# A transformer tower on one core: the order of loads, clears and small products before the first row is changed

**Profiler page.** The page is one execution under the profiler, slowest core; times in us unless marked ns, Lnnn a source line. Parts: engine busy times, 40 slices in busy tenths (PEclk is TensorE's granted clock), DMA queues, the critical chain, the costliest instruction groups (busy, mean ns, idle before and its releaser), DMA issues. The chain is left out here.

```text
span 1064.5 us, 29468 instructions
## 1 busy us (share of the span) xinstructions
PE 1000.5 (94%) x10088; PEld 820.6 (77%) x10088; DVE 862.9 (81%) x1971; ACT 748.2 (70%) x1838; POOL 185.5 (17%) x322
## 2 busy tenths in 40 slices
PE   3699999999999999999999999689999999999997
PEld 2477777777777777777777777468888888888886
DVE  4688888888888888888888887268888888888886
ACT  1167777777777777777777777447777777777775
POOL 3123222232232232232231221100000000000000
PEclk8599999999999999999999999779999999999999
DMA  3422322322322322322322321101111111111111
GB/s 74 117 60 74 86 61 77 85 58 80 86 56 79 88 58 75 90 58 73 93 58 73 85 66 34 34 4 49 49 50 45 48 47 51 50 47 47 47 51 40
DMA packets 115240, 66.57 MB, mean 63 GB/s; under 512 B 74680, under 2 KB 113856, under 8 KB 115100
## 3 DMA queue, kind: packets, MB, share of 16 engines
q1 hardware_dynamic: 115100, 64.68, 22.5%
HBM read 16.90 MB, written 16.38 MB: 31 GB/s over the span
## 5 line engine op out<-in xcount | busy, mean ns | idle before, releaser
L721 DVE TENSOR_REDUCE mx<-ps_s 125x2 f32<-125x500 f32 x512 | 332.9, 672 | 88.7 <-PE ps_s L885 86.4
L565 ACT ACTIVATE pt<-ps_st 125x500 f32<-125x500 f32 x512 | 296.7, 596 | 91.3 <-PE ps_st L912 89.4
L1120 ACT ACTIVATE hid<-ps_h,b_sel 128x250 f32<-128x250 f32 x512 | 198.2, 470 | 60.1 <-PE ps_h L1260 60.1
L910 PE MATMUL ps_st<-stacks 100*125 100x250 bf16 x1024 | 232.9, 280 | 1.9 <-DMA stacks<-mxt 1.3
L885 PE MATMUL ps_s<-stacks 96*125 96x250 bf16 x1024 | 200.5, 278 | 15.8 <-DVE mx L721 10.7
L912 PE MATMUL ps_st<-bf_consts 125*125 125x125 bf16 x1024 | 198.2, 219 | 0.0
L1260 PE MATMUL ps_h<-xt_all,ws 128*128 128x250 bf16 x1536 | 186.9, 271 | 0.0
L1270 PE MATMUL ps_e<-hid_h,ws 128*128 128x250 bf16 x1024 | 185.2, 270 | 0.1
L910 PEld LDWEIGHTS ps_st<-stacks 100*125 100x125 bf16 x1024 | 139.9, 137 | 29.9 <-ACT pt L565 21.7
L1260 PEld LDWEIGHTS ps_h<-xt_all,ws 128*128 x1536 | 149.9, 98 | 16.1 <-issue 0.2
L1193 DVE TENSOR_TENSOR hid_l<-hid,hid_h 128x1000 bf16<-128x1000 f32 x128 | 153.7, 1201 | 4.4
(11 more groups left out here) (172 smaller groups left out, 1354.2 us busy)
## 6 DMA issues: line engine op xcount, KB each, us to landing
stacks<-parts SPq DMA_DIRECT2D x384, 62.5 KB, 2.6
h_rows<-h_all SPq DMA_DIRECT2D x64, 125.0 KB
h_ring<-h_rows SPq DMA_DIRECT2D x64, 125.0 KB
out_h<-out_sb SPq DMA_DIRECT2D x64, 125.0 KB
wf<-in_w SPq DMA_DIRECT2D x16, 256.0 KB, 3.4
xq_rows<-xq SPq DMA_DIRECT2D x48, 62.5 KB
xe_rows<-xe SPq DMA_DIRECT2D x48, 62.5 KB, 2.5
x_raw<-in_x SPq DMA_DIRECT2D x16, 125.0 KB, 3.3
```

Source lines behind the costliest of these rows:

```text
L565: act.activation(pt[0:P, h, :, :].rearrange("p a t -> p (a t)"), ps_st[h % 2][0:P, 0:NT * T], ACT.Exp, scale=LAMBDA).then_inc(s_exp, 1)
L721: dve.tensor_reduce(mx[0:P, h * NT:(h + 1) * NT], ps_s[h % 2][0:P, 0:NT * T].rearrange("p (a t) -> p a t", a=NT), AX_X, ALU.max).then_inc( ...
L910: pe.matmul(dst, head(1, row, h, ROWS_ALL, t * P, P), head(0, row, h, ROWS_ALL, 0, T), start=True, stop=True)
L1120: last = act.activation(hid[:, k, c, :], ps_h[2 * k + half][:, j * T:(j + 1) * T], ACT.Gelu, bias=b1_sel[:, c, k, b:b + 1])
```

**Old kernel.**

| what | value |
|---|---|
| time, median of 3 | 1066.88 us (1066.85 to 1067.02) |
| profiled execution | 1066.26 us, its span 1064.5 us |
| TensorE busy (matmul) | 1000.5 us, 94% |
| VectorE busy | 862.9 us, 81% |
| ScalarE busy | 748.2 us, 70% |
| GpSimd busy | 185.5 us, 17% |
| granted clock, mean | 0.971 |

**Computes.**

```python
x_diff = concat([0, xt[:, 1:] - xt[:, :-1]])
x_emb = einsum('btc,dc->btd', x_diff, W_ve) + b_ve
x_smooth = (ewma(x_emb) + flip(ewma(flip(x_emb)))) * 0.5
h = einsum('btd,ed->bte', x_smooth, W_lin) + b_lin
h = h + attention(layernorm(h), w_qkv, w_out, b_out)   # softmax(q k^T / 4 + bias), 8 heads
h = h + experts(layernorm(h), ...)                     # 8 experts, the 2 best gates per row
```

**Modification.**

- The biases, the identity and the float constants are loaded by ScalarE's queue instead of SyncE's; the bf16 constants and constant rows are issued right behind w_qkv.
- Of the constant rows of `stacks` only partitions 96 to 99 come by DMA, for all four slots in one transfer with a broadcast source; partitions 0 to 95 are cleared by VectorE (slot 0), ScalarE (slot 1) and GpSimd (slots 2 and 3).
- TensorE does the spread product and the variance before the two products with w_qkv; ScalarE widens the deviation between the copies of these two products.
- VectorE does the scans of the first group after the centred embedding, and the spread terms before the copy into the fourth part of `w_raw`.
- The split of the weights into bf16 parts and their stacking are done in two halves: q and k first, then v and the embedding. The first q/k product waits for the first half of `w_in`, the first v product for the second.

```diff
-    rows = np.stack([np.tile(qrows, (1, NH)), np.tile(krows, (1, NH))], axis=1)[ROWS_DOT:ROWS_ALL]
+    rows = np.stack([np.tile(qrows, (1, NH)), np.tile(krows, (1, NH))], axis=1)[ROWS_MAX:ROWS_ALL]
     return (np.ascontiguousarray(np.concatenate(tables, axis=1)),
             bf16_pairs(np.concatenate([ident, diag.reshape(D, -1)], axis=1)),
-            bf16_pairs(rows.reshape(ROWS_ALL - ROWS_DOT, -1)), bf16_pairs(np.repeat(parts[ROWS_X:ROWS_IN, 3:], 2 * U * T, axis=1)))
+            bf16_pairs(rows.reshape(ROWS_ALL - ROWS_MAX, -1)), bf16_pairs(np.repeat(parts[ROWS_X:ROWS_IN, 3:], 2 * U * T, axis=1)))
...
 class Row:
...
         s_const, s_ident, s_x = sem("consts_loaded"), sem("identity_loaded"), sem("x_loaded")
-        s_w, s_b = sem("embedding_weights_loaded"), sem("embedding_biases_loaded")
-        s_rows, s_bf = [sem(f"stack_rows_loaded{i}") for i in range(RING)], sem("bf16_consts_loaded")
+        s_w, s_b, s_bl = sem("embedding_weights_loaded"), sem("embedding_bias_loaded"), sem("linear_bias_loaded")
+        s_rows, s_bf = sem("stack_rows_loaded"), sem("bf16_consts_loaded")
+        s_clear = [sem(f"stack_cleared{i}") for i in range(RING)]
         s_ones, s_wq = sem("ones_loaded"), sem("qkv_weights_loaded")
...
         s_wf, s_ws = sem("expert_weights_loaded"), sem("expert_weights_split")
...
         s_wd, s_wr = sem("weights_by_vector"), sem("router_weights")
-        s_wv, s_wo = sem("weights_ready"), sem("other_weights_loaded")
+        s_wv, s_wo, s_wi = sem("weights_ready"), sem("other_weights_loaded"), sem("stacked_weights")
...
         s_ends = sem("x_ends")
...
+        def to_clear(r):
+            return stacks[0:ROWS_MAX, r, :, :, :].rearrange("p w h t -> p (w h t)").bitcast(F32)
+
...
             return a.rearrange("p (o d) -> p o d", o=1).broadcast_to([a.shape[0], n, a.shape[1]])
...
                          W_ve.rearrange("d (o c) -> d o c", o=1).broadcast_to([D, U, C])).then_inc(s_w, 16)
...
             sp.dma_start(x_raw[:], x_group(0)).then_inc(s_x, 16)
-            sp.dma_start(b_ve_col[:], b_ve.rearrange("(d o) -> d o", o=1)).then_inc(s_b, 16)
-            sp.dma_start(b_lin_row[:], b_lin.partition_broadcast(D)).then_inc(s_b, 16)
-            sp.dma_start(identf[:], consts[:, 0:D]).then_inc(s_ident, 16)
-            sp.dma_start(const, consts[:, D:]).then_inc(s_const, 16)
-            sp.dma_start(own[:], consts[:, 2 * D:2 * D + U]).then_inc(s_const, 16)
             sp.dma_start(w_qkv[:], w_qkv_T).then_inc(s_wq, 16)
             sp.dma_start(b_out_row[:], b_out.partition_broadcast(D)).then_inc(s_wq, 16)
+            sp.dma_start(stacks[ROWS_MAX:ROWS_ALL, :, :, :, :].rearrange("p r w h t -> p r (w h t)").bitcast(F32),
+                         stack_rows.rearrange("p (o n) -> p o n", o=1).broadcast_to(
+                             [ROWS_ALL - ROWS_MAX, RING, NH * T])).then_inc(s_rows, 16)
+            sp.dma_start(bf_consts[:].bitcast(F32), consts16).then_inc(s_bf, 16)
+            sp.dma_start(xe_rows[ROWS_X:ROWS_IN, :, :, :].rearrange("p a u t -> p (a u t)").bitcast(F32),
+                         ones_rows).then_inc(s_ones, 16)
...
                 sp.dma_start(stacks[ROW_M:ROW_M + 2, row.slot, 0, :, :].rearrange("r h (t p) -> r (h t) p", t=NT),
...
-            def fill(r):
-                sp.dma_start(stacks[ROWS_DOT:ROWS_ALL, r, :, :, :].rearrange("p w h t -> p (w h t)").bitcast(F32),
-                             stack_rows).then_inc(s_rows[r], 16)
-
...
                 sp.wait_ge(s_qkh, row.count())
+                if not row.after(RING):
+                    sp.wait_ge(s_clear[row.slot], 1)
                 for which, to, part in ((0, 1, 1), (0, 2, 1), (1, 0, 2), (1, 1, 2)):
...
                                  parts[:, part, :]).then_inc(s_stack[row.slot], 16)
...
             sp.dma_start(w_out[:], w_out_T).then_inc(s_wo, 16)
...
             sp.dma_start(wrf[:, 1:1 + E], gate_w).then_inc(s_wo, 16)
-            fill(0)
-            sp.dma_start(bf_consts[:].bitcast(F32), consts16).then_inc(s_bf, 16)
-            sp.dma_start(xe_rows[ROWS_X:ROWS_IN, :, :, :].rearrange("p a u t -> p (a u t)").bitcast(F32),
-                         ones_rows).then_inc(s_ones, 16)
             normed_rows(0)
-            for r in range(1, RING):
-                fill(r)
...
                 here, new, nxt, done = (i.plus(k) for k in (5, 3, 1, -2))
...
             pool.wait_ge(s_pv, 5)
...
             both_averages(0)
+            pool.memset(to_clear(2), 0.0).then_inc(s_clear[2], 1)
             deviation_of_inputs(0)
...
             parts_of_x(0)
+            pool.memset(to_clear(3), 0.0).then_inc(s_clear[3], 1)
             for e in range(E):
...
             last.then_inc(s_pv, 1)
...
         def _(act):
+            act.dma_start(b_ve_col[:], b_ve.rearrange("(d o) -> d o", o=1)).then_inc(s_b, 16)
+            act.dma_start(b_lin_row[:], b_lin.partition_broadcast(D)).then_inc(s_bl, 16)
+            act.dma_start(identf[:], consts[:, 0:D]).then_inc(s_ident, 16)
+            act.dma_start(const, consts[:, D:]).then_inc(s_const, 16)
+            act.dma_start(own[:], consts[:, 2 * D:2 * D + U]).then_inc(s_const, 16)
             act.wait_ge(s_prep, 1)
             act.activation(warm[:], keep[:], ACT.Exp)
+            act.wait_ge(s_pv, 2)
+            act.copy(to_clear(1), zero[0:ROWS_MAX, :].broadcast_to([ROWS_MAX, NH * T])).then_inc(s_clear[1], 1)
...
             act.wait_ge(s_pw, 5)
...
             act.copy(w_raw[0:ROWS_X, 1:3, :].rearrange("p a d -> p (a d)"), ps_tail[0:ROWS_X, D:3 * D]).then_inc(s_wv, 1)
+            rstd_wide(0)
             act.wait_ge(s_pw, 6)
...
             act.copy(w_raw[ROWS_X:D, 1:3, :].rearrange("p a d -> p (a d)"), ps_o[ROWS_X:D, D:3 * D]).then_inc(s_wv, 1)
-            rstd_wide(0)
             normed_high(0)
...
                 dve.tensor_tensor(xh[:], xs[:], wide(ps_in[:, 0:T]), ALU.mult).then_inc(s_xh, 1)
...
             dve.memset(b_ve_wide[:], 0.0).then_inc(s_prep, 1)
+            dve.memset(to_clear(0), 0.0).then_inc(s_clear[0], 1)
             dve.wait_ge(s_prep, 4)
-            dve.wait_ge(s_b, 16 * 2)
+            dve.wait_ge(s_b, 16)
             dve.tensor_scalar(b_ve_wide[:], b_ve_wide[:], b_ve_col[:, 0:1], None, ALU.add).then_inc(s_wv, 1)
...
             dve.tensor_scalar(emb[:, 0, :], ps_in[:, 0:D], ALPHA / 2, None, ALU.mult).then_inc(s_wv, 1)
-            ends(0)
-            average_forward(0)
             dve.wait_ge(s_pw, 2)
+            dve.wait_ge(s_bl, 16)
             dve.tensor_tensor(emb[:, 1, :], ps_qk[:, 2 * D:3 * D], b_lin_row[:], ALU.add).then_inc(s_wv, 1)
...
             dve.tensor_reduce(emb_sum[:], emb[:], AX_X, ALU.add, negate=True).then_inc(s_wd, 1)
...
             for a in range(2):
...
                                          ALU.mult, ALU.add).then_inc(s_wd, 1)
+            ends(0)
+            average_forward(0)
             average_backward(0)
...
             dve.tensor_scalar(spread_0[:], ps_qk[:, D + 1:D + 2], 1.0 / D, EPS, ALU.mult, ALU.add).then_inc(s_wd, 1)
+            dve.wait_ge(s_wd, 6)
+            spread_terms(0)
             dve.wait_ge(s_wq, 16 * 2)
...
             dve.tensor_tensor(w_raw[ROWS_X:D, 3, :], emb[ROWS_X:D, 1, :], b_out_row[ROWS_X:D, :], ALU.add).then_inc(s_wd, 1)
-            dve.wait_ge(s_wd, 6)
-            spread_terms(0)
             variance_out(0)
...
             dve.wait_ge(s_wd, 8)
-            dve.tensor_copy(w_part[0][:], w_raw[:]).then_inc(s_wd, 1)
+
+            def split_weights(half):
+
+                of, made = slice(2 * half, 2 * half + 2), 8 + 4 * half
+                dve.tensor_copy(w_part[0][:, of, :], w_raw[:, of, :]).then_inc(s_wd, 1)
+                dve.wait_ge(s_wd, made + 1)
+                dve.tensor_tensor(w_rest[:, of, :], w_raw[:, of, :], w_part[0][:, of, :], ALU.subtract).then_inc(s_wd, 1)
+                dve.wait_ge(s_wd, made + 2)
+                dve.tensor_copy(w_part[1][:, of, :], w_rest[:, of, :]).then_inc(s_wd, 1)
+                dve.wait_ge(s_wd, made + 3)
+                dve.tensor_tensor(w_part[2][:, of, :], w_rest[:, of, :], w_part[1][:, of, :],
+                                  ALU.subtract).then_inc(s_wd, 1)
+
+            def stack_weights(half):
+                of, made = slice(2 * half, 2 * half + 2), 8 + 4 * half
+                dve.wait_ge(s_wd, made + 4)
+                dve.tensor_scalar(w_two[0][:, of, :], w_part[0][:, of, :], part_rows[0], None, ALU.mult).then_inc(s_wi, 1)
+                dve.wait_ge(s_wi, 3 * half + 1)
+                dve.scalar_tensor_tensor(w_two[1][:, of, :], w_part[1][:, of, :], part_rows[1], w_two[0][:, of, :],
+                                         ALU.mult, ALU.add).then_inc(s_wi, 1)
+                dve.wait_ge(s_wi, 3 * half + 2)
+                dve.scalar_tensor_tensor(w_in[:, of, :], w_part[2][:, of, :], part_rows[2], w_two[1][:, of, :],
+                                         ALU.mult, ALU.add).then_inc(s_wi, 1)
+
+            split_weights(0)
             normed_inputs(0)
```

(30 more changed lines are left out.)

**Estimate beforehand.** The prediction took a serial chain before the first scores at 35.06 us to set the opening's time; gains of 1.6 + 2.6 = 4.2 us take 1066.9 us to 1062.7 us, range 1060.2 to 1064.8 us.

**After the run.** The kernel needs nearly the same time, 0.33% less.

| | before | after |
|---|---|---|
| median | 1066.95 us (1066.68 to 1067.84, 6 runs) | 1063.49 us (1062.59 to 1064.38, 6 runs) |
| ratio of after to before | | 0.9967, 95% interval 0.9957 to 0.9977 |
| profiled execution, its span | 1066.26 us, 1064.5 us | 1064.38 us, 1062.2 us |
| first scores start | 35.06 us | 31.70 us |

What follows compares the result with a forecast made beforehand.

Steps and rivals of the forecast that it cites:

- an earlier chain up to the normed inputs: Opening, loads to normed inputs `xh`: `xh` near 17.6 us instead of 19.19 us, a gain of about 1.6 us.
- stack copies without fills beside them: Last pair of stack copies before the first scores: without three fills of constant rows beside it, some 2.6 us returns.
- ScalarE's weight copies would come about as late as before: Opening, before the weights' first split: the copies it waits for, as the cast at 16.30 us did, come about as late.
- the split stands ahead: VectorE in the opening: `xh` now also waits behind the first split of the weights, and four half-size steps follow.
- The second queue: First loads: the bias, fifth load of one queue and awaited until 6.50 us, should come some 2.5 us earlier.
- The clears: Clears of the constant rows in the opening: they fall where their engines idle and cost nothing.
- A shift of the first scores reaches the end: Pipeline after the opening, TensorE nearly always busy: a shift of the first scores reaches the end unchanged.
- The rival, TensorE's clock rising some 10 us later in the work: TensorE after the opening: changed rhythm delays the clock's rise, costs about 5 us, gives 1067.7 us; slower 0.04.

Runs made afterwards that it cites:

- the fastest kernel here: Changed kernel with normed inputs ahead of the split, copies on two queues, GpSimd's clears earlier, and added TensorE products through the opening: 1061.48 us, ratio 0.9946.

**Why the prediction was right, and which terms were off.**

The prediction added two terms, 1.6 us from an earlier chain up to the normed inputs and 2.6 us from stack copies without fills beside them, and expected 1062.7 us; measured were 1063.49 us. At the first scores the change gave 0.83 us before the last stack copies were issued and 2.53 us after it, 3.36 us in all against the 4.2 us of the sum. The large term was right in mechanism and size; the small one came to half its size, since one step of it failed.

- **The main cause.** The change gains because the fills of constant rows (three transfers of 406 KB, mostly zeros) no longer run beside the first row's stack copies. With the fill and clear part alone in the kernel before, the time went from 1066.95 to 1063.92 us and the first scores from 35.06 to 32.46 us, with the last pair of copies issued at the same instant (29.12 against 29.16 us); with the fills put back into the changed kernel the time went back to 1066.29 us. From 24 to 34 us the DMA engines were busy for 0.81 and 0.83 of the time in the two kernels with fills and for 0.24 in the two without. The prediction gave this term 2.6 us; the first scores moved by 2.6 us with this part alone.
- **The early chain, sized 1.6 us, gave 0.75 us.** The prediction expected the normed inputs at 17.6 us; they started at 18.44 us instead of 19.19 us. The step that failed is that ScalarE's weight copies would come about as late as before. They came 0.9 us later (the last one at 16.60 us against 15.70 us), because the products with w_qkv were put behind the spread product and the variance, and the split that the normed inputs wait for starts only after them. With the old order of the products the normed inputs start at 17.63 us and the first scores come at 30.82 us, 0.76 us earlier than the 31.58 us of the changed kernel profiled beside it. The prediction did see that the split stands ahead: with the normed inputs put ahead of it they start at 16.80 us, and the time falls to 1062.80 us. In the total time this term cannot be told from noise: the fill part alone gave 1063.92 us, the whole change 1063.49 us in one timing and 1063.94 us in another. Nor do the two terms simply add, as the sum took them to: with the fills put back, the early chain was worth only 0.17 us at the first scores of the one profile taken.
- **The second queue, expected to bring the bias 2.5 us earlier.** VectorE's bias step came 3.1 us earlier (3.39 against 6.50 us), but 1.7 us of that come from its waiting for one bias instead of two: with the loads back on one queue it starts at 4.80 us. And W_lin came 1.6 us later (4.90 against 3.28 us), so that the product that needs both starts at 5.49 us. With the loads on one queue this product starts at 5.24 us and the first scores come at the same 31.70 us. The single loads took longer with two queues: W_lin landed 3.6 us after its issue against 2.4 us, the identity 3.4 against 2.7 us. The Trainium skill, "DMA: Bandwidth & Descriptors", section "Issuing engines are not separate DMA queues", says that DMAs started by ScalarE, SyncE or GpSimd run on the same 16 DMA engines and interleave, and that issuing from several saves only issue time. The runs agree.
- **The clears, said to cost nothing.** In the changed kernel no cost shows at the first scores: they wait for none of the clears. But the fourth slot's clear on GpSimd stretches a cast of VectorE to 1.80 us. With the stack copies shared between two queues the first scores stayed at 31.57 us, because the copies and the product ahead of the scores then waited for VectorE's work behind that cast. With the clears moved away from it and the normed inputs ahead of the split as well, the scores came at 29.72 us; the clears were not moved alone.
- **A shift of the first scores reaches the end.** The scores came 3.36 us earlier and the time fell by 3.5 us in one timing and by 2.9 us in a second one of the same two kernels (1066.86 to 1063.94 us). Single executions differ: in the first profile of the changed kernel the first row's output came 2.9 us earlier (65.29 against 68.19 us), in its second profile 3.7 us (64.49 us). Further shifts arrived only in part: with the normed inputs ahead of the split the scores came 1.3 us earlier still, and the time fell by 0.7 to 1.1 us. And the fastest kernel here, 1061.48 us with TensorE kept busy, has its first scores at 31.59 us, so this instant alone does not set the time.
- **The rival, TensorE's clock rising some 10 us later in the work.** It did not come about in that size. Through the opening a pair of scores takes 0.65 us, as at 1.2 GHz. In the first profile of the changed kernel the clock rose within the first weighing, before 54.5 us of the span, and in the kernel before by 53.7 us, though the work was 3.4 us ahead: some 3 to 4 us later in the work. In the second profile of the changed kernel it rose near 50 us, at about the same point of the work as before:

```profile
52.34 1.81 PE L955 MATMUL ps_o<-pt,v_sb 125*17 125x250 f32 x16
...
54.46 0.38 PE L911 MATMUL ps_s<-stacks 96*125 96x250 bf16 x2
```

```profile
51.17 1.04 PE L955 MATMUL ps_o<-pt,v_sb 125*17 125x250 f32 x16
```

  The first fence is the timeline of the first profile, the second that of the second profile of the same kernel. The 16 products take 1.81 us and 1.04 us, and the first row's output comes 0.8 us apart. So one execution can lose about 0.8 us against another by the instant of the rise; that this makes up part of the spread of the times is likely but not shown.

**What to carry to other kernels.**

Before a transfer is called free because nobody waits for it yet, look at what lands while it runs: 1.2 MB, mostly zeros, that nobody waited for cost 2.6 us here because small copies on the chain ran beside them. When a chain has two branches that meet at one instruction, moving work from one branch to the other gains only until they are level; here the reordering overshot, and putting the instruction ahead of a step it did not need was worth more than the reordering. A gain in the opening should be followed to the first steady row, since the next wait, here the copies of the max rows, takes some of it back.

**What the runs showed of the hardware that was not expected.**

- GpSimd beside VectorE: a 128x256 cast from f32 to bf16 took 0.29 us with GpSimd idle and 1.80 us beside GpSimd's clear of 96x2000, which itself took 1.76 us. A subtraction of 128x256 took 0.42 us alone and 1.23 us beside GpSimd's subtraction of 128x500. The Trainium skill, "GPSIMD Engine Reference", section "Key points", says that GpSimd shares its SBUF interfaces with VectorE and contends with instructions in a 2-port mode or with two SBUF inputs. The subtraction, with two such inputs, agrees; whether the cast ran in a 2-port mode no run here shows. Not every step beside a clear is slowed: the product of `spread_x` on VectorE, which reads PSUM and one input in SBUF, took 0.29 us beside the third slot's clear, as in the kernel before without it.
- The granted clock in the profile's rows does not always fit the matmuls. From 22 to 48 us it stands at 0.50 in one profile of the changed kernel and at 1.00 in another, with 63 and 64 matmuls that were busy for 16.16 and 16.30 us. The columns are us, then busy us and count of PE, PEld, DVE, ACT and POOL, then the granted clock, the DMA share and GB/s; one row from each profile:

```profile
22.00:48.00 26.00, 16.16 (x63) 9.91 (x64) 20.60 (x38) 5.02 (x11) 7.83 (x17) 0.50 0.30 83
```

```profile
22.00:48.00 26.00, 16.30 (x64) 10.04 (x65) 20.63 (x38) 5.16 (x11) 7.76 (x17) 1.00 0.30 83
```

  In both a pair of scores takes 0.65 us in this stretch. The level of the clock was therefore read from the duration of like matmuls (0.65 against 0.38 us for the pair).
- A load of 0.5 KB, the bias, landed 3.9 us after its issue when it was the second of SyncE's queue beside ScalarE's loads, though in the kernel before it landed in 2.2 us as the fourth of one queue.
